# Group scores as row-tile pairs in eight key blocks, and the value product moved behind two score products

**Profile.** How to read it: one execution, slowest core, us unless ns; L and a number is a source line. 1 busy time by engine, 2 the same in 40 slices (tenths; PEclk the granted TensorE clock), 3 DMA queues, 4 the chain that set the end, 5 groups by cost and what they waited for, 6 DMA issues and landing times.

```text
span 1411.0 us, 24101 instructions
## 1 busy us (share of the span) xinstructions
PE 1270.0 (90%) x7776; PEld 395.1 (28%) x7776; DVE 675.4 (48%) x1396; ACT 1172.4 (83%) x1390; POOL 124.8 (9%) x138
## 2 busy tenths in 40 slices
PE   0998799999989999989999899999899999977785
PEld 0453322222212222212222122222122222545564
DVE  6663334444434444334344344444344443487988
ACT  3573499999979999979999899999799999567473
POOL 2343210000000000000000000000000001230104
PEclk9999999999999999999999999999999999988998
DMA  5223211010000000000010000000000000000003
GB/s 173 57 68 97 60 30 32 30 26 24 23 26 23 23 23 23 24 25 23 27 32 30 27 22 25 23 23 23 26 23 23 23 23 2 1 1 0 0 1 119
DMA packets 33238, 45.38 MB, mean 32 GB/s; under 512 B 6727, under 2 KB 25031, under 8 KB 33095
## 3 DMA queue, kind: packets, MB, share of 16 engines
q1 hardware_dynamic: 33095, 43.61, 10.4%
HBM read 30.87 MB, written 12.58 MB: 31 GB/s over the span
## 4 chain that ended last, share of the span: by engine, by line
PE 70%; DVE 11%; DMA 4%; ACT 4%; issue 4%; SPq 4%; POOL 1%; DVEq 0%; ACTq 0%; POOLq 0%
PE ps L1256 31%; PE ps L1245 20%; PE ps L1197 9%; SPq L252 4%; PE ps L1157 3%; PE ps L1150 3%; DMA q_two<-shift_row 3%; DVE stats L681 2%; ACT work L562 2%; DVE work L1043 1%; PE ps L1264 1%; DVE v_sb L1004 1%; DMA parts<-shift_row 1%; DVE y_sb L1004 1%; DVE y_sb L725 1%
## 5 line engine op out<-in xcount | busy, mean ns | idle before, releaser
L562 ACT ACTIVATE work<-ps 128x1024 f32<-128x1024 f32 x1024 | 994.5, 1021 | 77.6 <-PE ps L1245 47.2
L1256 PE MATMUL ps<-work,v_head 128*32 128x512 f32 x4096 | 553.7, 613 | 0.5 <-ACT work L562 0.5
L812 DVE TENSOR_REDUCE group_max<-ps 128x1 f32<-128x512 f32 x512 | 345.0, 689 | 400.9 <-PE ps L1197 400.9
L1245 PE MATMUL ps<-q_two,k_two 64*128 64x512 f16 x1408 | 278.3, 393 | 42.8 <-ACT work L562 22.1
L1245 PEld LDWEIGHTS ps<-q_two,k_two 64*128 64x128 f16 x1408 | 67.4, 92 | 428.1 <-ACT work L562 346.9
L1245 PE MATMUL ps<-parts 64*128 64x512 f16 x640 | 124.6, 386 | 7.7 <-DMA parts<-shift_row 5.2
L1197 PE MATMUL ps<-group_sums,q_two 32*128 32x512 f16 x352 | 112.3, 387 | 7.3 <-DMA q_two<-q_parts 5.5
L1256 PEld LDWEIGHTS ps<-work,v_head 128*32 128x32 f32 x4096 | 81.0, 108 | 119.9 <-issue 110.1
L341 POOL TENSOR_TENSOR v_head<-v_sb,one_col 128x256 f32<-128x256 f32 x32 | 19.6, 614 | 968.1 <-PE ps L1256 968.1
L913 DVE COPY square<-ps 128x512 f32<-128x512 f32 x32 | 22.1, 692 | 130.6 <-PE ps L1256 130.6
L1245 PEld LDWEIGHTS ps<-parts 64*128 64x128 f16 x640 | 30.5, 92 | 178.5 <-ACT work L562 155.0
(11 more groups left out here) (147 smaller groups left out, 880.6 us busy)
## 6 DMA issues: line engine op xcount, KB each, us to landing
k_two<-k_parts SPq DMA_DIRECT2D x44, 128.0 KB
x_sb<-in_x SPq DMA_DIRECT2D x8, 512.0 KB, 8.9
out<-y_sb SPq DMA_DIRECT2D x8, 512.0 KB, 2.9
q_parts<-parts SPq DMA_DIRECT2D x16, 240.0 KB, 2.5
k_parts<-parts SPq DMA_DIRECT2D x16, 240.0 KB, 2.5
k_two<-k_parts SPq DMA_DIRECT2D x44, 64.0 KB
q_two<-q_parts SPq DMA_DIRECT2D x44, 64.0 KB
k_two<-k_parts SPq DMA_DIRECT2D x44, 60.0 KB
```

What stands on the lines that cost most here:

```text
L562: nc.scalar.activation(probs[:, (m * KB + kb) % RING, half * 2 * CT:(half + 1) * 2 * CT].rearrange("p (a q) -> p a q", a=2), ps[:, half * ...
L812: nc.vector.tensor_reduce(group_max[:, m % 2, j:j + 1], ps[:, bank, :], AX_X, ALU.max).then_inc(s_gmax, 1)
L1245: last = nc.tensor.matmul(ps[:, half * 2 + n, :], kT[m % 3][rows, kb * P:(kb + 1) * P], qT[m % 3][rows, half * CT:(half + 1) * CT], start= ...
L1256: last = nc.tensor.matmul(ps[c * VW:(c + 1) * VW, 6 + m % 2, :], v_head[:, m % 2, kb, :], probs[:, (m * KB + kb) % RING, c * CT:(c + 1) * ...
```

**Starting point.**

| | us |
|---|---|
| time before, median of 3 (1414.24 to 1415.37) | 1414.4 |
| profiled execution, its own time | 1412.87 |
| its span | 1411.0 |
| TensorE busy (90% of the span) | 1270.0 |
| ScalarE busy (83%) | 1172.4 |
| VectorE busy (48%) | 675.4 |
| 1024 exponentials of 128 x 1024 | 994.5 |
| 4096 value product records | 553.7 |
| 2048 score product records | 402.9 |
| 512 group score records | 163.2 |
| 512 maxima of 128 x 512 | 345.0 |

**Reference program.**

```python
q = proj_h(v @ Wq.T)      # heads of (x0, 15 clipped dimensions)
k = proj_h(v @ Wk.T)
vv = jnp.transpose((v @ Wv.T).reshape(B, T, h, dh), (0, 2, 1, 3))
sc = (-jnp.einsum('bhqi,bhki->bhqk', q[..., :1], k[..., :1])
      + jnp.einsum('bhqc,bhkc->bhqk', q[..., 1:], k[..., 1:])) / dh ** 0.5
at = jax.nn.softmax(sc, axis=-1)
out = jnp.einsum('bhqk,bhkc->bhqc', at, vv)
```

**Change tried.** Group scores of heads 1 to 31 run in pairs, the two products of a pair on the two 64-row tiles (63 rows, both parts of the queries) into banks 4 and 5 with one signal, in blocks 3 to 10; the maxima of a pair are one reduction over both banks, and the next pair waits for it. The maxima are turned in block 11. Within a block the order on TensorE is now: scores of half 1, group pair, scores of half 0 of the next block, value product; before it was scores of half 1, value product, scores of half 0, group score. The group scores of head 0 stay single, now with 63 rows.

```diff
-G_FIRST, G_STEPS = 0, 13
+G_FIRST = 3
+PAIRS = KB // 2
...
+        def groups_of(g):
+
+            return PAIRS + g * PAIRS if not isinstance(g, int) or g > 0 else 0
...
+            def max_groups(g, m, pair):
+                j = BLOCK_ORDER[2 * pair]
+                dve.wait_ge(s_gps, groups_of(g) + (pair + 1))
+                nc.vector.tensor_reduce(group_max[:, m % 2, j:j + CB + 1:CB], ps[:, 4:6, :], AX_X,
                                         ALU.max).then_inc(s_gmax, 1)
...
+            def group_product(m, j, bank):
+
                 f, q0 = j // CB % 2, j // (2 * CB) * CT + j % CB * P
+                rows = slice(f * HALF, f * HALF + SHIFT_AT)
+                return nc.tensor.matmul(ps[:, bank, :], qT[m % 3][rows, q0:q0 + P], group_sums[rows, :],
+                                        start=True, stop=True)
...
+            def group_scores(g, m, pair):
+
+                if pair == 0:
                     pe.wait_ge(s_gsum, g + 1)
-                    after(pe, s_shrow, g)
-
-                after(pe, s_gmax, g * KB + (n if bank == 3 else n - 1))
-                rows = slice(f * HALF, f * HALF + SUM_ROWS)
-                nc.tensor.matmul(ps[:, bank, :], qT[m % 3][rows, q0:q0 + P], group_sums[rows, :],
-                                 start=True, stop=True).then_inc(s_gps, 1)
+                    pe.wait_ge(s_shrow, g)
+                pe.wait_ge(s_gmax, groups_of(g) + pair)
+                for f in range(2):
+                    last = group_product(m, BLOCK_ORDER[2 * pair + f], 4 + f)
+                last.then_inc(s_gps, 1)
...
                 for kb in range(KB):
                     scores(g, m, kb, 1)
+                    if kb == G_FIRST and not last:
+                        pe.wait_ge(s_q[(m + 1) % 3], loaded)
+                    if G_FIRST <= kb < G_FIRST + PAIRS and not last:
+                        group_scores(g + 1, m + 1, kb - G_FIRST)
+                    if kb + 1 < KB:
+                        scores(g, m, kb + 1, 0)
+                    elif not last:
+                        scores(g + 1, m + 1, 0, 0)
                     if kb > 0:
                         weigh(g, m, kb - 1)
                     elif not first:
                         weigh(g - 1, m - 1, KB - 1)
-                    if kb + 1 < KB:
-                        scores(g, m, kb + 1, 0)
-                    elif not last:
-                        scores(g + 1, m + 1, 0, 0)
                     if kb == 1 and not first:
                         turn_out(g - 1, m - 1)
-                    if kb == G_FIRST and not last:
-                        pe.wait_ge(s_q[(m + 1) % 3], loaded)
-                    if G_FIRST <= kb < G_FIRST + G_STEPS and not last:
-                        for j in range((kb - G_FIRST) * KB // G_STEPS, (kb - G_FIRST + 1) * KB // G_STEPS):
-                            group_scores(g + 1, m + 1, j, 4 + j % 2)
-                    if kb == G_FIRST + G_STEPS and not last:
+                    if kb == G_FIRST + PAIRS and not last:
                         turn_max(g + 1, m + 1, 4)
```

More of the change, by code:

```diff
@@ L47 @@
 HALF = P // 2
-SUM_ROWS = 2 * DH
 SHIFT_AT = HALF - 1
@@ L807, in sum_groups, with first_max @@
                                         ALU.add).then_inc(s_gsum, 1)
-            def max_groups(g, m, n, bank):
+            def first_max(n):
                 j = BLOCK_ORDER[n]
-                dve.wait_ge(s_gps, g * KB + (n + 1))
-                nc.vector.tensor_reduce(group_max[:, m % 2, j:j + 1], ps[:, bank, :], AX_X,
+                dve.wait_ge(s_gps, n + 1)
+                nc.vector.tensor_reduce(group_max[:, 0, j:j + 1], ps[:, 3, :], AX_X, ALU.max).then_inc(s_gmax, 1)
+            def max_groups(g, m, pair):
+                j = BLOCK_ORDER[2 * pair]
+                dve.wait_ge(s_gps, groups_of(g) + (pair + 1))
+                nc.vector.tensor_reduce(group_max[:, m % 2, j:j + CB + 1:CB], ps[:, 4:6, :], AX_X,
                                         ALU.max).then_inc(s_gmax, 1)
@@ L833, in first_maxima @@
                 for j in GROUPS_AT.get((c, step), ()):
-                    max_groups(0, 0, j, 3)
+                    first_max(j)
             to_token(0)
@@ L932, in head @@
                     copy_out(g - 1, m - 1)
-                for j in range(KB):
-                    if j == 1 and not first:
+                for pair in range(PAIRS):
+                    if pair == 0 and not first:
                         divide(g - 1, m - 1)
-                    max_groups(g + 1, m + 1, j, 4 + j % 2)
+                    max_groups(g + 1, m + 1, pair)
                 shift_rows(g + 1, m + 1, 4)
@@ L1185, in values, with first_scores @@
                 last.then_inc(s_vps, 1)
-            def group_scores(g, m, n, bank):
-                j = BLOCK_ORDER[n]
+            def group_product(m, j, bank):
                 f, q0 = j // CB % 2, j // (2 * CB) * CT + j % CB * P
+                rows = slice(f * HALF, f * HALF + SHIFT_AT)
+                return nc.tensor.matmul(ps[:, bank, :], qT[m % 3][rows, q0:q0 + P], group_sums[rows, :],
+                                        start=True, stop=True)
+            def first_scores(n):
                 if n == 0:
-                    pe.wait_ge(s_gsum, g + 1)
-                    after(pe, s_shrow, g)
-                after(pe, s_gmax, g * KB + (n if bank == 3 else n - 1))
-                rows = slice(f * HALF, f * HALF + SUM_ROWS)
-                nc.tensor.matmul(ps[:, bank, :], qT[m % 3][rows, q0:q0 + P], group_sums[rows, :],
-                                 start=True, stop=True).then_inc(s_gps, 1)
+                    pe.wait_ge(s_gsum, 1)
+                after(pe, s_gmax, n)
+                group_product(0, BLOCK_ORDER[n], 3).then_inc(s_gps, 1)
+            def group_scores(g, m, pair):
+                if pair == 0:
+                    pe.wait_ge(s_gsum, g + 1)
+                    pe.wait_ge(s_shrow, g)
[3 more added lines that the diff above has]
+                last.then_inc(s_gps, 1)
             def turn_max(g, m, bank):
-                pe.wait_ge(s_gmax, g * KB + KB)
+                pe.wait_ge(s_gmax, groups_of(g + 1))
                 nc.tensor.transpose(ps[0:KB, bank, 0:P], group_max[:, m % 2, :], ident_sb[:, :]).then_inc(s_shT, 1)
@@ L1206, in first_groups @@
                 for j in GROUPS_AT.get((c, step), ()):
-                    group_scores(0, 0, j, 3)
+                    first_scores(j)
             pe.wait_ge(s_scaled, 2)
```

**Effect.** Change in run time: -2.6%.

After the change the kernel takes 1376.8 us (median of 4 runs, 1376.5 to 1384.74), against 1414.9 us for the kernel before (4 runs): a ratio of 0.9743, 95% interval 0.9708 to 0.9779. That is 38.1 us less; the forecast was 1365 us, in a range of 1342 to 1393.

What follows compares the result with a forecast made beforehand. TensorE's slots were taken as the bound, ScalarE close behind; of 3.6 us a head saved on TensorE, ScalarE allowed 1.6 us in each of 31 heads, 50 us, giving 1365 us, range 1342 to 1393.

Steps and rivals of the forecast that it cites:

- TensorE's slots are the bound in blocks with a group score: Attention loop, per block of 128 keys: TensorE's slots, 1.96 us in all, set the time, with ScalarE close behind.
- Part of a slot is the change of tile shape, about 0.1 us in each block: TensorE, score and group products all on 64-row tiles: an estimated 0.1 us less a block, 1.6 us a head.
- The group scores out of 5 of 13 blocks, 1.6 us a head: TensorE: a pair costs no more than one product, so five 0.32 us slots, 1.6 us a head, go.
- The shift row ready two blocks earlier ends the 0.43 us wait: TensorE: the shift row is ready two blocks earlier, which ends the 0.43 us wait for its DMA.
- The rival, a reduction over two banks that comes too late: Group pairs: the next pair waits 0.2 us for both banks, 8 pairs in 31 heads; about 1425 us; slower, chance 0.08.
- 1.6 us less in each of 31 heads, 50 us: Heads: ScalarE, with about 0.3 us for turning the output, allows 30.4 us a head against 32.0 now; 50 us less.
- The turn of the loop was taken as unchanged: Loop over heads: the stall at each turn was expected to stay, as was the work before and after the heads.

**Why the prediction was right, and where its sizes were off.**

The kernel became 38 us faster (1414.9 to 1376.8 us); the forecast was 50 us, and the time lies in its range. The main cause is the tile shape of the group scores: with their products alone put on the 64-row tiles that the scores use, and nothing else changed, the kernel took 1385.4 us, 28.3 us less than the kernel before beside it; with only that undone in the kernel after, it took 1393.7 us, 17 us more. On top of the tile shape, and with the old order of products, the pairs, the 8 blocks in place of 13 and the shift row that is ready earlier brought 7.3 us more together (1378.1 us); the new order added nothing clear of the noise (1376.8 us). Of these smaller parts the shift row alone was taken back, in the new order: with the group pairs in blocks 5 to 12 the kernel took 1390.3 us, 13.5 us more. Part of these 13.5 us only makes good what the new order costs: in it the first score product of a head comes one value product sooner behind the turned maxima, and the new order put alone into the kernel before made it 11 us slower.

**"TensorE's slots are the bound in blocks with a group score": right.** A slot is the distance from the start of one product to the start of the next. Before, four slots of 0.32, 0.32, 0.32 and 1.00 us left TensorE no idle time in such a block, 1.96 us, and the exponentials' cadence, the distance from one start to the next, was 0.977 us. After, a block takes 1.87 us on average and the cadence is 0.933 us, half of that; ScalarE is now the limit.

**"Part of a slot is the change of tile shape, about 0.1 us in each block": right in kind and size, and it was the main term.** A group product of 512 columns starts 0.23 us after the score product before it when both are on 64-row tiles, and 0.32 us when it is on 32-row tiles; the difference, 0.09 us, is about the length of one weight load (0.10 us), and in the trace the load of the group product's weights lies inside the score product in the first case and starts with its own slot in the second. The Trainium skill, "TensorEngine Tiling (Array Packing)", section "Key Properties", says that a change of tiling mode drains TensorE; this trace agrees with a price for the change, 0.09 us here; whether that is the drain itself or the weight load that cannot start ahead of it, no run here tells apart. The forecast counted it in all 16 blocks, 1.6 us a head, but only the 8 blocks with a pair hold a group product.

**"The group scores out of 5 of 13 blocks, 1.6 us a head": time that bought little.** On the TensorE side it is there, but ScalarE has no use for most of it. Once the tile shape is kept, cutting the group products to 128 of 512 columns changed nothing (1376.5 us against 1376.8 us). The number of slots was not isolated by itself. With pairs on 32-row tiles in 8 blocks the kernel gained 20 us; in its trace two blocks without a pair take 3.75 us (value products at 656.98 and 660.73 us), 1.87 us each at ScalarE's pace, against 1.96 with a pair. From that, an estimate: 5 x 0.09 x 31 = 14 us at most from the slots. How the 20 us divide between the slots and the earlier shift row stays open.

**"The shift row ready two blocks earlier ends the 0.43 us wait": right.** TensorE's waits for the DMA that brings the shift row were 13.9 us between 400 and 1100 us of the execution and are gone.

**The value product behind both score products: the forecast gave it no term of its own, rightly.** With the old order put back the kernel took 1378.1 us, the same as after. On the old 32-row tiles the order alone made the kernel slower, 1424.6 us; in its trace the DMA waits at the heads' starts grew from 13.9 to 25.4 us in those 700 us.

**The rival, a reduction over two banks that comes too late: it did not happen.** One reduction of 1024 columns takes 1.23 us, less than the 1.29 us for two of 512; it ended at 663.25 us, and the next pair began at 663.43. The rival's sum was also off: 0.2 us for 8 pairs in 31 heads is 50 us, which takes the forecast of 1365 us back to about 1415 us, not to 1425.

**The term that came out too large is "1.6 us less in each of 31 heads, 50 us".** An ordinary head came out at 30.75 us where 30.4 was expected, 1.3 us less than before. Its exponentials were sized rightly, 30.03 us (runs of 18.76 and 11.27) where about 30.1 was allowed; but the gaps at the turned output and the turned maxima are 0.72 us together, where 0.3 was allowed. And not all heads gain. These are the first exponentials behind a turn of the loop over six heads, two of the kernel before (L562) and one of the kernel after (L566; the next is at 782.36, 6.52 us idle):

```profile
604.22 1.02 ACT L562 ACTIVATE work<-ps 128x1024 f32<-128x1024 f32 x1 [3.61 <-issue]
802.89 1.02 ACT L562 ACTIVATE work<-ps 128x1024 f32<-128x1024 f32 x1 [3.54 <-issue]
...
590.12 2.86 ACT L566 ACTIVATE work<-ps 128x1024 f32<-128x1024 f32 x3 [6.17 <-issue]
```

Six heads with one turn took 198.67 us before (604.22 to 802.89 us) and take 192.24 after (590.12 to 782.36): with five ordinary heads of 32.03 and 30.75 us, the head with the turn is left with 38.5 us both times. The three such cycles of each trace gained 5.1 to 6.4 us, where six heads at 1.6 us would be 9.6. The turn of the loop was taken as unchanged, and instead it cost 1.3 us more beyond an ordinary head (6.5 before, 7.8 after, in this cycle). ScalarE stands 6.2 to 6.6 us there in the four turns of the kernel after, 3.5 to 3.9 us in those of the kernel before, followed by shorter waits in both. The longer stand did not come from the tile shape (3.5 to 3.7 us with that alone), and little of it from the order (4.0 to 4.7 us with the new one alone, 5.7 to 6.8 with the old one put back); with the pairs two blocks later it was 6.6, 7.3, 3.5 and 3.8 us. So it came mainly with the pairs and the blocks they stand in; why stays open.

**What to carry to other kernels.**

Look at the distance between the starts of neighbouring products, not at their modelled lengths: where a small product on another tile shape stands between two larger ones, bringing it to their shape can be worth more than making it smaller, even if it then contracts twice as many rows. When two engines are almost equally loaded (here a block took 1.96 us on TensorE and 1.87 us at ScalarE's pace), cap every gain on one by the cadence of the other, and count apart the iterations that end at a loop turn. If a head's first work hangs on a small transfer, place what feeds it early enough that the transfer lies under the work before it, and look again whenever the order of that work changes; here two blocks later cost 13.5 us.

**What the hardware showed that was not expected.**

The weights of a pair on 64-row tiles were loaded while another pair ran on the same row groups: a load at 661.38 us for the group pair, 0.01 us after the score pair on the same two tiles began. The Trainium skill, "TensorE: Matmul & The Clock Gate", Part 3 ("Packing small matmuls — row/col tiling"), lists that weight loads overlap products in flight only where the row groups differ, though its text above that list also allows a load into the background weight buffer; this trace differs from the list, and the trace decides.

The turn of a loop is followed by a stretch at the lower clock. Windows of the kernel after around a turn (busy us and count by engine, granted clock, DMA share, GB/s):

```profile
776.00:783.00 7.00, 0.97 (x6) 0.14 (x2) 0.00 (x0) 0.64 (x1) 0.00 (x0) 0.70 0.29 83
783.00:789.00 6.00, 5.56 (x24) 0.96 (x25) 0.69 (x1) 4.16 (x5) 0.61 (x1) 0.50 0.13 40
790.00:796.00 6.00, 5.86 (x48) 1.31 (x50) 3.16 (x4) 6.00 (x7) 0.00 (x0) 1.00 0.00 0
```

TensorE is busy for 0.97 of 7 us, then has a granted clock of 0.50 (1.2 GHz) from 783 to 789 us, and 1.00 (2.4 GHz) again from 790. The kernel before has the same behind its turn at 802.89 us: 0.50 from 804 to 807 us and 1.00 from 808. In the slow stretch a value product takes 1.93 us instead of 1.06:

```profile
783.98 1.93 PE L1276 MATMUL ps<-work,v_head 128*32 128x512 f32 x8
```

So part of what a turn costs is not the standing itself but the products after it.

A long run of exponentials without an idle gap in the profile is not at one pace either: 0.933 us from start to start in the kernel after, 0.959 us with the old order put back, 0.977 us before, at a mean length of 1021 to 1025 ns. For the kernel before TensorE's 1.96 us a block account for it; why the old order's pace is 0.959 us was not isolated.
